# A 32-head self-attention scored from bf16 parts stacked in depth, and a linear context attention summed over the context itself

**Trace summary.** The page is one execution under the profiler, slowest core; times in us unless marked ns, Lnnn a source line. Parts: engine busy times, 40 slices in busy tenths (PEclk is TensorE's granted clock), DMA queues, the critical chain, the costliest instruction groups (busy, mean ns, idle before and its releaser), DMA issues. The chain is left out here.

```text
span 6993.6 us, 99585 instructions
## 1 busy us (share of the span) xinstructions
PE 5808.4 (83%) x34724; PEld 3229.1 (46%) x34724; DVE 4067.7 (58%) x8607; ACT 3125.3 (45%) x7764; POOL 1084.1 (16%) x1140
## 2 busy tenths in 40 slices
PE   5799898969578749999998897788877788888877
PEld 3344443424345424444445554333333575557754
DVE  5566576839521247667682332889888665525631
ACT  3465555520123225455453111889889334532211
POOL 4333232004333421001000002111100000001100
PEclk8899999979799979999998898999998899998998
DMA  3323232130388632223211113322321000031100
GB/s 117 95 80 97 80 93 68 56 113 0 123 246 258 201 98 84 80 77 89 60 49 31 33 37 104 96 88 86 94 72 49 31 7 1 1 116 50 46 16 26
DMA packets 284005, 550.46 MB, mean 79 GB/s; under 512 B 31998, under 2 KB 189572, under 8 KB 264692
## 3 DMA queue, kind: packets, MB, share of 16 engines
q1 hardware_dynamic: 265172, 494.00, 24.0%
q0 software_dynamic: 18336, 50.09, 1.9%
HBM read 415.25 MB, written 128.75 MB: 78 GB/s over the span
## 5 line engine op out<-in xcount | busy, mean ns | idle before, releaser
L2755 DVE TENSOR_REDUCE t<-banks 128x1 f32<-128x512 f32 x2048 | 1347.2, 687 | 361.5 <-PE banks L2634 296.3
L2863 ACT ACTIVATE t<-banks 128x1024 f32<-128x1024 f32 x1024 | 1049.6, 1025 | 700.7 <-PE banks L2662 547.6
L3094 ACT ACTIVATE t<-banks,t 128x256 f32<-128x256 f32 x2048 | 939.9, 542 | 82.2 <-DVE t L3031 60.1
L2634 PE MATMUL banks<-t 96*128 96x512 bf16 x2048 | 792.0, 395 | 134.1 <-PEq L67 79.6
L3031 DVE TENSOR_REDUCE t<-banks 128x4 f32<-128x1024 f32 x512 | 623.0, 1218 | 98.0 <-PE banks L2977 56.1
L2675 PE MATMUL banks<-t 128*17 128x256 f32 x8192 | 642.4, 385 | 16.4 <-ACT t L2831 13.5
L2662 PE MATMUL banks<-t 97*128 97x256 bf16 x4096 | 618.9, 273 | 0.0
L3094 ACT ACTIVATION_READ_ACCUMULATOR t<-banks,t 128x1 f32 x2048 | 523.4, 274 | 0.0
L2662 PEld LDWEIGHTS banks<-t 97*128 97x128 bf16 x4096 | 387.1, 98 | 221.0 <-issue 77.4
L2634 PEld LDWEIGHTS banks<-t 96*128 96x128 bf16 x2048 | 197.3, 97 | 624.5 <-DVE t L2755 421.2
L2990 PE MATMUL banks<-t 128*17 128x256 f32 x4096 | 326.1, 404 | 163.4 <-DVE t L3042 111.4
(11 more groups left out here) (436 smaller groups left out, 9253.7 us busy)
## 6 DMA issues: line engine op xcount, KB each, us to landing
t<-in_L_ffn_w SPq DMA_DIRECT2D x127, 640.0 KB, 5.8
t<-scratch_k SPq DMA_DIRECT2D x192, 384.0 KB
t<-scratch_k SPq DMA_DIRECT2D x192, 256.0 KB
scratch_k<-t SPq DMA_DIRECT2D x128, 384.0 KB, 15.4
xn_feat<-in_ctxT SPq DMA_DIRECT2D x80, 512.0 KB, 15.7
t<-in_ctxT SPq DMA_DIRECT2D x48, 512.0 KB
scratch_k<-t SPq DMA_DIRECT2D x192, 128.0 KB, 2.4
t<-scratch_k SPq DMA_DIRECT2D x192, 128.0 KB
```

Source lines behind the costliest of these rows:

```text
L2634: mm = nc.tensor.matmul(ps[:, 4 + g % 2, :], qstack[0:SHIFT, h, t * P:(t + 1) * P], kstack[0:SHIFT, slot(h), kc * KC:(kc + 1) * KC], start ...
L2755: nc.vector.tensor_reduce(gm[:, h % 2, g // NK, g % NK:g % NK + 1], ps[:, 4 + g % 2, :], AX.X, ALU.max).then_inc(max_done, 1)
L2863: nc.scalar.activation(p[:, i % 3, :].rearrange("p (b t) -> p b t", b=2), ps[:, 2 * (i % 2):2 * (i % 2) + 2, :], ACT.Exp).then_inc(exp_don ...
L3094: nc.scalar.activation(p[:, i % SL, j * T:(j + 1) * T], ps[:, 2 * (i % 3) + j // 2, (j % 2) * T:(j % 2 + 1) * T], ACT.Exp, bias=nm[:, i % ...
```

**Old kernel.**

| what | value |
|---|---|
| time, median of 3 | 6992.88 us |
| the profiled execution: time, span | 6995.77 us, 6993.6 us |
| TensorE busy, VectorE busy, ScalarE busy, GpSimd busy | 5808.4, 4067.7, 3125.3, 1084.1 us |
| mean granted TensorE clock | 0.923 |
| layer 2 attention, from the memset of `vz` to the output product | 5783.35 to 6169.67 us |
| in it, batch 0's first score to batch 1's first score | 5799.30 to 5895.07 us |
| in it, batch 0's last copy out of PSUM to batch 1's first score | 5881.59 to 5895.07 us |
| the same stretch, TensorE busy, granted clock (5783 to 6170) | 348.09 us, 0.96 |
| layer 3 context sums, from the first context load to the output product | 6329.67 to 6685.90 us |
| in it, batch 0's first product to batch 1's first product | 6333.42 to 6423.70 us |
| the same stretch, TensorE busy, granted clock (6329 to 6686) | 306.14 us, 0.91 |
| the same stretch, GpSimd, `L622`, one centring of a pair | 1059 ns, 64 times |

**Computes.**

```python
def _L2_ffn_ref(x, ln_g, ln_b, wq, wk, wv, wo, ...):       # H = 32 heads of hd = 8
    xn = (x - mu) / jnp.sqrt(var + 1e-05) * ln_g + ln_b
    q = (xn @ wq).reshape(B, S, H, hd)                     # k, v in the same way
    att = jnp.einsum('bqhd,bkhd->bhqk', q, k) / np.float32(np.sqrt(hd))
    p = jax.nn.softmax(att, axis=-1)
    o = jnp.einsum('bhqk,bkhd->bqhd', p, v).reshape(B, S, D) @ wo + x
    ...                                                    # then 8 experts of 64 tokens each
```

```python
def _L3_xattn_ref(x, y, Wq, bq, Wk, bk, Wv, bv, Wp, bp):   # H = 16 heads of D = 16
    q = jax.nn.softmax(_heads(x @ Wq.T + bq), axis=-1)
    k = jax.nn.softmax(_heads(y @ Wk.T + bk), axis=-1)
    v = _heads(y @ Wv.T + bv)
    k_cumsum = jnp.sum(k, axis=-2, keepdims=True)
    D_inv = 1.0 / jnp.sum(q * k_cumsum, axis=-1, keepdims=True)
    kv = jnp.einsum('bhnd,bhne->bhde', k, v)
    out = q + jnp.einsum('bhnd,bhde->bhne', q, kv) * D_inv
    return out.transpose(0, 2, 1, 3).reshape(...) @ Wp.T + bp
```

**Change tried.** In layer 2, q and k are projected for all batches at once, split into three bf16 parts each, and stored to a scratch in DRAM. They come back as stacks of 72 rows, in which each of the 9 pairs of a q part and a k part meets once; the stacks of the next batch are loaded during `attend`. V is projected for all batches at once and the weights of the last product get 128 columns instead of 32. The two maxima of a head become one instruction.

In layer 3, only keys are projected. Their softmax is multiplied with the untransposed context and a column of ones, loaded as a second input, and the sums of a batch (256x257) are transposed and multiplied by the value weights once per batch. All four batches run in one phase; the normalisation of the keys moves from VectorE to GpSimd.

```diff
 # attend
+    joint = spans[0][1] == spans[1][1]
+            if coming is not None:
+                @block.sync
+                def _(sp):
+                    coming[0](sp, coming_in)
+                    sp.wait_ge(coming_in, 16 * coming[1])
+                    if joint:
+                        nc.vector.tensor_reduce(nm[:, i % 4, :], ps[:, SCORES[i % 3], 0:total].rearrange(
+                            "p (s w) -> p s w", s=2), AX.X, ALU.max, negate=True).then_inc(max_done, 1)
+                        return
 # new: split_small_heads, 8 units of 128x512
+                        mm = nc.tensor.matmul(ps[:, i, :], w[:, kind, k, m * P:(m + 1) * P],
+                                              x[:, k, n * BANK:(n + 1) * BANK], start=k == 0, stop=k == CT - 1)
...
+                    nc.scalar.mul(parts[:, i % 4, 0, :], ps[:, i, :], scaled(i)).then_inc(high_done, 1)
...
+                    nc.vector.scalar_tensor_tensor(out=rest[:, i % 2, :], in0=ps[:, i, :], scalar=scaled(i),
+                                                   in1=parts[:, i % 4, 0, :], op0=ALU.mult,
+                                                   op1=ALU.subtract).then_inc(rest_done, 1)
+                    nc.vector.tensor_copy(parts[:, i % 4, 1, :], rest[:, i % 2, :]).then_inc(middle_done, 1)
+                    nc.vector.tensor_tensor(parts[:, i % 4, 2, :], rest[:, i % 2, :], parts[:, i % 4, 1, :],
+                                            ALU.subtract).then_inc(low_done, 1)
...
+                        columns = dest[kind, part, :, 16 * m:16 * (m + 1), n * BANK:(n + 1) * BANK]
+                        sp.dma_start(columns.rearrange("d h n -> h d n"), parts[:, i % 4, part, :])
 # l2_ffn
+            split_small_heads(core, w, xaT, HD ** -0.5, d["scratch_h"])
+            linear_tokens(core, xaT, w[:, 2, :, :], CT, C, lambda t, product: nc.vector.tensor_copy(
+                xa_tok[:, t, :], product))
+            def load_stacks(sp, b, landed):
+                for r in range(3):
+                    sp.dma_start(qstack[b % 2][3 * HD * r:3 * HD * (r + 1), :, :],
+                                 d["scratch_h"][0, :, :, :, b * T:(b + 1) * T].rearrange("p d h n -> (p d) h n"))
+                for slot in range(9):
+                    sp.dma_start(kstack[b % 2][HD * slot:HD * (slot + 1), :, :],
+                                 d["scratch_h"][1, slot // 3, :, :, b * T:(b + 1) * T])
             for b in range(B):
-                        ...  # q, k, v products of the batch; xb copied
-                        for h in range(NH):
-                            nc.vector.tensor_scalar(qz[:, h, :], q[:, h // 16, :], mask8[:, h % 16:h % 16 + 1], None,
-                                                    ALU.mult)
-                            for j in range(4):
-                                nc.vector.tensor_copy(dst[:, :, j, HD * j:HD * (j + 1)], src[:, :, j, :])
+                        for t in range(2):
+                            nc.vector.tensor_copy(
+                                vz[:, t, :, :].rearrange("p g (j s) -> p g j s", s=BLOCK)[:, :, :, 0:HD],
+                                xa_tok[:, 2 * b + t, :].rearrange("p (g j c) -> p g j c", g=2, c=HD))
 # score
-                        mm = nc.tensor.matmul(bank[:, t * T:(t + 1) * T], qz[:, h, t * P:(t + 1) * P], k[:, h // 16, :],
+                        mm = nc.tensor.matmul(bank[:, t * T:(t + 1) * T], qstack[b % 2][0:SPLIT, h, t * P:(t + 1) * P],
+                                              kstack[b % 2][0:SPLIT, h, :], start=True, stop=True)
 # weigh
-                        mm = nc.tensor.matmul(out[32 * g:32 * g + 32, 0:T], vz[:, t, h, :], probs[:, t * T:(t + 1) * T],
+                        mm = nc.tensor.matmul(out[:, 0:T], vz[:, t, g, j * P:(j + 1) * P], probs[:, t * T:(t + 1) * T],
 # l3_xattn, TensorE
-                                for k in range(CT):   # for each of 2 tiles and 2 kinds (keys, values)
-                                    mm = nc.tensor.matmul(out, ctx[:, ch % 2, k, (2 * i + t) * P:(2 * i + t + 1) * P],
-                                                          wkv[:, k, kind * C:(kind + 1) * C], start=k == 0,
-                                                          stop=k == CT - 1)
+                def project(j):                       # for each of 2 tiles, keys alone
+                            mm = nc.tensor.matmul(ps[:, j % 4, t * C:(t + 1) * C], ctx[:, g % 2, k, column:column + P],
+                                                  wkv[:, k, 0:C], start=k == 0, stop=k == CT - 1)
-                                mm = nc.tensor.matmul(ps[:, 4 + f, 0:P + 1], kk[:, j % 3, i, f * P:(f + 1) * P],
-                                                      v[:, j % 4, i, f, :], start=j == 0 and i == 0,
+                def sums(j):                          # for each of 2 tiles and 2 halves f
+                            mm = nc.tensor.matmul(ps[:, low_bank(b) + f, 0:C + 1], kk[:, j % 4, t, f * P:(f + 1) * P],
+                                                  y[:, g % 4, 2 * (j % 2) + t, :], start=j % PAIRS == 0 and t == 0,
+                def turn(b):                          # 4 transposes of 128x128
+                def values(b):                        # 4 products of 128 columns with wkv[:, k, C + f * P:...]
+                def apply(b):                         # 4 products of 256 columns, as before
+                for j in range(B * PAIRS + APPLY_AT + 1):
+                    if j < B * PAIRS:
+                        project(j)
+                    if 0 <= j - LAG < B * PAIRS:
+                        sums(j - LAG)
 # l3_xattn, other engines
+                    sp.dma_start(y[:, g % 4, :, 0:C],
+                                 d["ctx"][b, ch * KC:(ch + 1) * KC, :].rearrange("(t p) c -> p t c", p=P))
-                        nc.vector.tensor_tensor(h2(kk[:, j % 3]), h2(ek[:, j % 4]), spread2(ksmall[:, 2, j % 2]),
-                                                ALU.mult).then_inc(k_ready, 1)
+                    nc.gpsimd.tensor_tensor(h2(kk[:, j % 4]), h2(ek[:, j % 4]), spread2(ksmall[:, 2, j % 4]),
+                                            ALU.mult).then_inc(k_ready, 1)
-                        nc.scalar.copy(v[:, j % 4, :, :, 0:P], ps[:, 2 * (j % 2) + 1, :].rearrange(
-                            "p (t f c) -> p t f c", t=2, f=CT)).then_inc(v_ready, 1)
```

More of the change, by code:

```diff
@@ L527, in _ @@
                     nc.scalar.copy(qT[:, :, half * BANK:(half + 1) * BANK], ps[:, CT * half:CT * half + CT, :])
-        pairs = [(ch, i) for ch in range(S // KC) for i in range(CH // 2)]
-        with phase(core) as (block,):
+        PAIRS, CHUNKS, LAG = S // (2 * P), S // KC, 3
+        TURN_AT, PROJECT_AT, APPLY_AT = LAG + 1, LAG + 3, LAG + 5
+        batch_at = lambda j, offset: (j - offset) // PAIRS - 1 if j - offset >= PAIRS and (j - offset) % PAIRS == 0 else None
+        names = ["ctx_a", "ctx_b", "y_a", "y_b", "y_c", "y_d", "ones_done", "product_ready", "k_biased", "max_done",
+                 "centred", "exp_done", "sum_done", "inverted", "k_ready", "kv_done", "m_copied", "m_turned", "mT_copied",
+                 "projected", "step", "made", "applied", "res_done"]
@@ new lines, in l3_xattn, with _, after, biased @@
+        with phase(core, *names) as (block, ctx_a, ctx_b, y_a, y_b, y_c, y_d, ones_done, product_ready, k_biased,
+                                     max_done, centred, exp_done, sum_done, inverted, k_ready, kv_done, m_copied,
+                                     m_turned, mT_copied, projected, step, made, applied, res_done):
+            ctx_in, y_in = (ctx_a, ctx_b), (y_a, y_b, y_c, y_d)
+            h2 = lambda ap: ap.rearrange("p t (h c) -> p (t h) c", h=H)
+            flat = lambda ap: ap.rearrange("p t h -> p (t h)")
+            spread2 = lambda ap: flat(ap).unsqueeze(2).to_broadcast([P, 2 * H, D])
+            low_bank = lambda b: 4 + 2 * (b % 2)
+            @block.sync
+            def _(sp):
+                for g in range(B * CHUNKS):
+                    b, ch = g // CHUNKS, g % CHUNKS
+                    if g >= 2:
+                        sp.wait_ge(product_ready, 2 * (g - 1))
+                    sp.dma_start(ctx[:, g % 2, :, :],
+                                 d["ctxT"][b, :, ch * KC:(ch + 1) * KC].rearrange("(k p) n -> p k n", p=P)
+                                 ).then_inc(ctx_in[g % 2], 16)
+                    if g >= 4:
+                        sp.wait_ge(kv_done, 2 * (g - 3))
+                    sp.dma_start(y[:, g % 4, :, 0:C],
+                                 d["ctx"][b, ch * KC:(ch + 1) * KC, :].rearrange("(t p) c -> p t c", p=P)
+                                 ).then_inc(y_in[g % 4], 16)
+            @block.tensor
+            def _(pe):
+                def project(j):
+                    g = j // 2
+                    if j % 2 == 0:
+                        pe.wait_ge(ctx_in[g % 2], 16 * (g // 2 + 1))
+                    if j >= 4:
+                        pe.wait_ge(k_biased, j - 3)
```

(192 more changed lines are left out.)

185 lines of the change are left out of this document (32 added, 153 removed).

**Effect.** New time over old: 0.9733, so faster.

| what | before | after |
|---|---|---|
| time, median | 6993.01 us (6990.83 to 6994.87, 4 runs) | 6805.69 us (6803.82 to 6807.66, 4 runs) |
| ratio, 95% interval | | 0.9733 (0.9722 to 0.9745) |
| span of the profiled execution | 6993.6 us | 6801.9 us |
| TensorE, VectorE, ScalarE, GpSimd busy | 5808.4, 4067.7, 3125.3, 1084.1 us | 5643.6, 3996.0, 3088.2, 1155.7 us |
| mean granted clock | 0.923 | 0.921 |

The kernel is 187.3 us faster.

What follows compares the result with a forecast made beforehand. The prediction took TensorE to bound both stretches. Layer 2 was to give about 55 us net and layer 3 about 86: 6993 - 55 - 86 = 6852 us, range 6810 to 6900.

Steps and rivals of the forecast that it cites:

- layer 2: 128 heads: Layer 2 attention: each head falls from 2.48 to some 1.85 us, saving about 79 us over 128 heads.
- layer 2: longer fill and drain of the pipeline: Layer 2 attention: a longer fill and drain gives back perhaps 10 us of what the shorter gaps save.
- layer 2: three joints between batches: Layer 2: the gap between batches shrinks from 13.5 to about 4.5 us, 9 us each, 27 in all.
- layer 2: work ahead of the first score: Layer 2: new serial projection and splitting 24 us, V 10, first load 16; 41 us net of batch 0's earlier phase.
- layer 3: 64 pairs: Layer 3 context attention: half the projection but wider sums, 3.5 us a pair instead of 4.34, saving 54 us.
- layer 3: joints, turn and value products, tail: Layer 3: three joints removed save 42 us; new products and a longer tail return about 10, leaving 32.
- transposes and weighing stay: Layer 2 head: only scoring shortens, 0.97 to about 0.35 us; transposes keep 0.53 and weighing 0.98 us.
- the forecast's one pass for four: Layer 2 scoring: bf16 scores take one pass where float32 takes four, about 0.35 us instead of 0.97.
- the forecast's strongest way to a slower kernel: Other engines' chains keep heads at 2.48 us and stretch pairs to 5 us: about 7027 us; chance of slower 0.03.
- The first load of stacks: Layer 2, ahead of the first score: loading the first stacks is a new serial phase of 16 us.
- The later loads: Layer 2: loads of stacks after the first hide in `attend`, so they add no time.
- 14 us of each joint: Layer 3: one phase removes about 14 us of each of three joints between batches, 42 us in all.

**Why the time fell further than forecast.**

The two stages fell by 79.5 and 105.7 us where 55 and 86 were forecast. The mechanism held in both: TensorE sets the pace, and it got less to do and fewer stops. Three terms of the sum were mis-sized by more than 10 us: two savings (the heads of layer 2, the joints of layer 3) were put too low and one cost (the work ahead of the first score) too low as well:

| term, us | forecast | measured |
|---|---|---|
| layer 2: 128 heads | -79 | -109 |
| layer 2: longer fill and drain of the pipeline | +10 | +10 |
| layer 2: three joints between batches | -27 | -33 |
| layer 2: work ahead of the first score | +41 | +52 |
| layer 3: 64 pairs | -54 | -56 |
| layer 3: joints, turn and value products, tail | -32 | -49 |

A head is scored, transposed and weighed (its probabilities are multiplied with the values); a joint is the stretch between the pipelines of two batches. The +41 and +52 are the new work (50 forecast, 68 measured) less what batch 0's own phase took before (9 forecast, 16 measured).

**The step that failed: a head of 1.85 us, with "transposes and weighing stay".** Only the score products were to become shorter (0.97 to about 0.35 us), while transposes and weighing kept their 0.53 and 0.98 us. A head took 1.63, and the missing 30 us of the 128 heads have two parts of about the same size. The first is the score products: with the weighing put back to 32 columns of weights in the changed kernel, transposes and weighing took exactly their 0.53 and 0.98 us, and a head was 1.74 us all the same, because scoring took 0.23 and not 0.35 (some 14 us). The second is a term that the sum put at nothing: the weights of the weighing had gone from 32 to 128 columns, while its products keep their count and the columns that they stream. This is worth another 0.12 us a head (some 15 us). Two changes crossed with each other show both, in the time of a head at full clock:

| time of a head | weights of the weighing 32 wide | 128 wide |
|---|---|---|
| float32 scores | 2.48 us (kernel before) | 2.17 us |
| bf16 scores | 1.74 us | 1.63 us (kernel after) |

With the widening alone put into the kernel before, its time fell to 6964.1 us from 6992.1, a ratio of 0.996 (0.9946 to 0.9974), with the same products; 34 us came from the heads, and 5 went to zeroing a wider tile. With the narrow weights put back into the changed kernel, the layer 2 stage took 461.2 us instead of 447.6. Neither run separates the width from the placement of the narrow products at one of four column groups, which goes with it. The Trainium skill, page "TensorEngine Tiling (Array Packing)", section "Key Properties", says that changing the tiling mode drains TensorE; by that rule each head of the kernel before pays at both ends of its weighing. The traces agree in place and sign, with 0.10 us from the first transpose to the first narrow product and 0.11 to 0.12 us from there to the next score; they do not show a drain as such. With float32 scores a third 0.10 us goes with the width, on the score products; with bf16 scores it doesn't, and no run tells why.

**What the bf16 scores are worth.** Two float32 score products took 0.87 us and two bf16 ones 0.23, about a quarter, as the forecast's one pass for four has it. With every bf16 score product issued four times a head took 2.18 us, the layer 2 stage 70.0 us more, and the kernel 6877 us. So the shorter scores are worth 0.54 us a head, about 70 us, and they are the larger cause of layer 2's gain. This also answers the forecast's strongest way to a slower kernel, that the chains of the other engines keep a head at 2.48 us: they did not. The waits of the changed kernel (5870 to 5890; who waited for whom, total us, times, longest) show what comes next:

```profile
DVE t L1679 <- PE banks L1973: 2.0, 8, 0.3
PEld banks L1661 <- DVE t L1691: 1.6, 7, 0.3
ACT t L1717 <- DVE t L1679: 1.4, 7, 0.2
```

The transposes (`L1661`) now wait for VectorE's normalisation (`L1691`) in every other head, which explains the scoring step's 0.36 us against 0.23. The windows view (stretch, length, busy time of TensorE, its weight loads, VectorE, ScalarE, GpSimd, granted clock, DMA share, GB/s):

```profile
5870.00:5895.00 25.00, 24.99 (x153) 19.12 (x151) 21.49 (x65) 23.06 (x78) 0.00 (x0) 1.00 0.00 1
```

ScalarE is busy for 23.06 of 25 us and VectorE for 21.49. At 1.63 us a head the other engines are nearly as full as TensorE. In the heads that do not wait, the three steps take 0.23, 0.43 and 0.87 us, 1.53 together; the waits hold the average at 1.63, so the width, worth 0.31 us beside float32 scores, is worth only 0.12 beside bf16. No run puts the two separate maxima back, so what the joint maximum contributes is not shown.

**The first load of stacks, forecast 16 us, took 32.** The new work ahead of the first score had been put at 24 us for the projection and splitting, 10 for the values and 16 for the load. The first two took about 23 and 11, so the load is the part that was mis-sized. Its 2.36 MB are fetched in rows of 512 B, and its size in bytes alone does not explain the time: the k part, half of the bytes, ran at 55 GB/s against 140 for q. The Trainium skill, page "DMA: Bandwidth & Descriptors", section "Rules for kernel authors", says that an outermost dimension of fewer than 16 confines a DMA to at most as many engines. The trace agrees in direction alone: the loads of k land on 8 partitions each, and the busy share of the 16 engines fell from 0.89 in a stretch of q to 0.59 in one of k, which is above the 0.50 of 8 engines, while the rate fell by more than the share, from 142 to 53 GB/s. The loads of k are also smaller (128 KB against 384), and no run isolated the cause. The later loads were hidden under the heads, as forecast.

**Layer 3: pairs as forecast, joints too small.** A pair was to fall from 4.34 to 3.5 us by projecting half as much while its sums double, and fell to 3.46, with GpSimd far from full. The joints between batches, less the new products and a longer tail, were to give 32 us and gave 49. With the new arithmetic kept but one phase per batch, the stage took 348.4 us against 300.8 with one phase for all: of the 105.7 us, 58.1 come from the arithmetic and 47.6 from the joints, 15.9 each. A joint holds no single large wait but a chain: last normalisations, sums, copy, turn, values, apply, two reciprocals of 1.75 us, barrier, load of 3.9 us, first products at half clock. The forecast had 14 us of each joint go and 10 us in all come back. In fact the whole joint went, some 20 us each (the batches of before began 90.3, 88.5 and 88.5 us apart, of which 16 pairs are 69.4), and 3.1 us a batch came back for the turn, value and apply products inside the stream, about 9 in all. So what went was the mis-sized term, and not what came back.

**The main cause of the outcome** is that TensorE, which sets the pace in both stages, got less to do and fewer stops. In layer 2 the heads gave 109 us, of which shorter scores are about 70 and weights of one width throughout the rest, and the joints 33, against 52 us of new serial work ahead of the first score and 10 of a longer fill and drain. In layer 3 less work a pair gave about 57 us and three joints gone 48. Layer 2's part alone gave 76.5 us and layer 3's alone 105.9, 182 of the 187.

**What to carry to other kernels.**

Before you write that a neighbouring step stays as it is, look at what surrounds each group of matmuls: a change in the width of the weights had a price at both ends of the group here (0.12 us a head beside bf16 scores, 0.31 beside float32), and it stands in the starts of the timeline, not in the durations. Price the changed step itself by its start-to-start time as well: the bf16 scores took 0.23 us, not the 0.35 of the estimate. Price a joint between phases by the whole distance from the last full-speed iteration to the next, less the work that has to be done anyway, and not by its barrier. When a load becomes serial, look at the shape and size of each of its DMAs (here 8 partitions and 128 KB went with the low rate), not only at how many bytes they bring together.

**What the runs showed of the hardware that was not expected.**

- The same float32 products (256 columns, two a head) took 0.86 us a head with weights 128 wide and 0.98 us with weights 32 wide; the narrow shape saved nothing, and the step before it took 0.10 us longer too.
- Four issues of bf16 products 72 deep and one float32 product 128 deep took the same time on TensorE: 0.88 and 0.87 us for 256 by 256 scores.
- DMAs of 128 KB to 8 partitions with rows of 512 B, issued one behind the other on one queue, ran at about 55 GB/s; those of 384 KB to 24 partitions with the same rows at about 140 GB/s.
- GpSimd ran two operations a pair (1.06 us each, as the one before) beside VectorE, busy for 32 of 48 us, and neither became slower: VectorE's operations on a pair kept their 0.68 to 0.69 us.
- Zeroing a tile of 128x8704 float32 numbers on GpSimd took 7.35 us, one of 128x2048 1.80 us.
